# Gated cross-attention on one Trainium2 core: the moves of the maxima's high part issued from ScalarE's queue

## The chip, the cores and the metric

The kernel runs on one core of one Trainium2 chip. The metric is the device time in microseconds (us) of one execution.
## The reference

For 32 batches of 128 rows of 1024 numbers: layer norm of x, projections to queries (from x) and to keys and values (from a second input), attention with a softmax over the keys, an output projection, a gated residual, a second layer norm, and a router of 64 experts of which the best 8 are kept.

```python
qh, kh, vh = (interfere(proj(...)) for each)     # 64 heads of 16 numbers
scores = jnp.einsum('bhqdm,bhkdm->bhqkm', qh, kh) / math.sqrt(dk)
weights = jax.nn.softmax(scores, axis=3)
out = jnp.einsum('bhqkm,bhkdm->bhqdm', weights, vh)
x = x + jnp.tanh(g_xattn[0]) * (out @ Wo.T + bo)
logits = layernorm(x) @ router_weight.T + router_bias
topk_w, topk_idx = jax.lax.top_k(softmax(logits), 8)
x = x + jnp.tanh(g_ffn[0]) * (layernorm(x) * sum(topk_w) + mix of expert_bias)
```

## The kernel before

Three stages run one after the other. Two of them project keys with values, and queries, and write them to memory as a high and a low part. The third, the attention stage, takes about half of the time (from 1,292 us on), and all of the change lies in it.

The attention stage handles a batch in 16 units of 4 heads. Four units make a quarter (`NQ` = 4 quarters, `UQ` = 4 units). Each engine has a program of its own, written out as steps, one step for each unit, and step u of every engine does what is due then for several batches at once (a table `AT` gives the step of each part). Six batches stand unrolled at the start, 24 run in a hardware loop, two and the tail stand unrolled at the end.

For each unit PE computes scores into `pS` (`score`), DVE takes their maxima into `nmax`, and nine steps later PE computes the transposed scores again with the maxima subtracted (`shift`, into `pT`), which ACT turns into exponentials (`probT`). The subtraction is done by the matmul itself: the operand `qp` of a quarter has 96 rows of queries and, below these, four rows that hold the negated maxima, two of their high part and two of their low part. These four rows come about once a quarter, at the steps 4n + 5:

- PE turns `nmax` into `pR` (`turn_m`).
- ACT copies 16 rows of `pR` into `mT_hi`, rounded (`split_m`, semaphore `m_hi`).
- DVE subtracts and writes the rest, `mT_lo` (semaphore `m_lo`).
- Four DMAs of 4 KB, two of the high part and two of the low part, move `mT` into the four rows of `qp` (`place_maxima`); they count up `m_in[n]`, on which `shift` waits with the first unit of the quarter, four steps later.

At the same steps 4n + 5 PE also weighs an earlier quarter's values (`weigh`, into `pO`), ACT copies `pO` to `outT` (`copy_out`), and at the next step PE turns `outT` back (`turn_out`, into `pR`), after a wait on that copy:

```python
pe.wait_ge(out_copied, b * NQ + n + 1)
```

ACT's step writes, for each n in turn, `copy_out` of quarter n and then `split_m` of quarter n. Since the two that fall in the same step belong to different quarters (`copy_out` of quarter 2 falls together with `split_m` of quarter 0 of the next batch), the order on ACT differs: in the steps of `split_m` for quarters 0 and 1 the split stands first and the copy behind it, in those for quarters 2 and 3 the copy stands first.

SP issues every load. Its order is written by hand (`batch`): for each quarter nine loads of queries and keys (`load_quarter`, three of `qp` and six of `kbd`), which may start when the last `shift` of that quarter in the batch before is done, then `place_maxima` of the quarter two further back, and in between one load of values (`vn`), one of x (`xr`) and one store of the result. PE's `score` waits at the first unit of each quarter for the nine loads.

Of the kernel before, what the change touches and what calls it, by code (L numbers as in the profile page):

```python
# [15 lines left out]
F32 = mybir.dt.float32  # L16
# [20 lines left out]
def wait(engine, semaphore, value):  # L37

    if not (isinstance(value, int) and value <= 0):
        engine.wait_ge(semaphore, value)  # L40
# [546 lines left out]
def attention_output_stage(nc, k, q_hi, q_lo, k_hi, k_lo, v, x, out):  # L587
# [9 lines left out]
    UB = 2 * KC  # L597
    UH = HE // 2
    QC = 2
    NQ = KC // QC  # L600
    UQ = UB // NQ
    SR = 3 * PR
# [3 lines left out]
    HALF = PAIRS * QC  # L606
# [43 lines left out]
    with ExitStack() as ctx:  # L650
        def sb(name, shape, dt=F32):
            return ctx.enter_context(nc.sbuf_tensor(f"at_{name}", shape, dt))
# [4 lines left out]
        def sem(name):  # L657
            return nc.alloc_semaphore(f"at_{name}")

        qp = [sb(f"qp{n}", [QR, PAIRS, QC, P], F32R) for n in range(NQ)]  # L660
# [4 lines left out]
        mT = [[sb(f"mT{n}_{part}", [2 * PAIRS * QC, P], F32R) for part in ("hi", "lo")] for n in range(2)]  # L665
# [33 lines left out]
        m_in = [sem(f"m_in{n}") for n in range(NQ)]  # L699
# [5 lines left out]
        m_turned, m_hi, m_lo = sem("m_turned"), sem("m_hi"), sem("m_lo")  # L705
        shifted, exped, summed = sem("shifted"), sem("exped"), sem("summed")
# [49 lines left out]
        @block.sync  # L756
        def _(sp):
            def load_quarter(b, n):
                if isinstance(b, int) and b == 0:
                    sp.wait_ge(zeroed, n + 1)  # L760
                wait(sp, shifted, (b - 1) * UB + (n + 1) * UQ)
                cols = slice(n * QC * P, (n + 1) * QC * P)
                for j, q in enumerate((q_hi, q_lo, q_hi)):
                    sp.dma_start(qp[n][j * PR:(j + 1) * PR, :, :, :].bitcast(F32).rearrange("r q c t -> r q (c t)"),  # L764
                                 q[b].rearrange("(q r) n -> r q n", r=PR)[:, :, cols]).then_inc(qk_in[n], 16)
                for j, kk in enumerate((k_hi, k_hi, k_lo)):
                    for a in range(2):
                        r = j * PR + a * DK
                        sp.dma_start(kbd[n][r:r + DK, a, :, :, :].bitcast(F32).rearrange("r q c t -> r q (c t)"),  # L769
                                     kk[b].rearrange("(q r) n -> r q n", r=PR)[a * DK:(a + 1) * DK, :, cols]).then_inc(qk_in[n], 16)  # L770

            def place_maxima(b, n):

                sp.wait_ge(m_lo, b * NQ + n + 1)
                for part in range(2):
                    for a in range(2):
                        r = SR + 2 * part + a
                        sp.dma_start(qp[n][r:r + 1, :, :, :].bitcast(F32).rearrange("a q c t -> a (q c t)"),  # L778
                                     mT[n % 2][part][a * HALF:(a + 1) * HALF, :].bitcast(F32)).then_inc(m_in[n], 16)

            def load_x(b, s):
                wait(sp, scaled, b - 1)
                sp.dma_start(xr[s][:, :], x[b]).then_inc(x_in[s], 16)  # L783

            def store(b, s):
                sp.wait_ge(final_done, (b + 1) * halves)
                sp.dma_start(out[b], xn[s][:, :]).then_inc(stored[s], 16)

            def batch(b, s):

                attend = not isinstance(b, int) or b < B
                for n in range(NQ):
                    if attend:
                        load_quarter(b, n)
                    if attend and n == 0:
                        wait(sp, v_filled, FILLS * b)
                        sp.dma_start(vn[:, :], v[bass.ds(b * S, S), :]).then_inc(v_in, 16)  # L797
                    before = n < 2
                    if not (isinstance(b, int) and not 0 <= b - before < B):
                        place_maxima(b - before, (n - 2) % NQ)  # L800
                    if n == 0 and not (isinstance(b, int) and not 0 <= b - 2 < B):
                        load_x(b - 2, s)
                    if n == 2 and not (isinstance(b, int) and not 0 <= b - 4 < B):
                        store(b - 4, s)

            for b in range(ROUND * PEELED):
                batch(b, b % 2)
            with sp.Fori(PEELED, B // ROUND) as i:
                for s in range(2):
                    batch(i * ROUND + s, s)  # L810
            for b in range(B, B + 4):
                batch(b, b % 2)
            for s in range(2):
                sp.wait_ge(stored[s], 16 * (B // 2))
# [160 lines left out]
        @block.scalar  # L975
        def _(act):
            def exponentials(U, u, b, s):

                act.wait_ge(shifted, U + 1)
                wait(act, summed, U - RING + 1)  # L980
                nc.scalar.activation(probT[u % RING][:, :, :], pT[u % 2][:, :, :], ACT.Exp).then_inc(exped, 1)  # L981

            def split_m(b, n):

                act.wait_ge(m_turned, b * NQ + n + 1)
                if not (isinstance(b, int) and b == 0 and n < 2):
                    act.wait_ge(m_in[(n - 2) % NQ], (b + n // 2) * (16 * MOVES))
                nc.scalar.activation(mT[n % 2][0][:, :], pR[0:2 * PAIRS * QC, 0, :], ACT.Copy).then_inc(m_hi, 1)

            def copy_out(b, n):  # L990

                act.wait_ge(summed, b * UB + (n + 1) * UQ)
                wait(act, out_turned, b * NQ + n - 1)
                nc.scalar.activation(outT[n % 2][:, :, :], pO[:, :, :], ACT.Copy).then_inc(out_copied, 1)

            def take_att(b, s, n):

                act.wait_ge(att_turned, b * NQ + n + 1)
                if n == 0:
                    wait(act, projected, (b - 1) * 2)  # L1000
                nc.scalar.activation(att[s][0][:, n * QC:(n + 1) * QC, :], pR[:, 0:QC, :], ACT.Copy).then_inc(att_hi, 1)

            def copy_n(b, h):
                act.wait_ge(n_turned, b * 2 + h + 1)
                if h == 0:
                    wait(act, lt_done, b)
                nc.scalar.activation(xnT[:, CH * h:CH * (h + 1), :], pZ[:, :].rearrange("p (c t) -> p c t", t=P),
                                     ACT.Copy).then_inc(n_copied, 1)

            def copy_lt(b):  # L1010
                act.wait_ge(lt_done, b + 1)
                wait(act, l_turned, b)
                nc.scalar.activation(logitT[:, :], pZ[:, 0:P], ACT.Copy).then_inc(lt_copied, 1)

            def router_exponentials(b):
                act.wait_ge(neg_max, b + 1)
                nc.scalar.activation(expo[:, :], logit[:, 1, :], ACT.Exp, bias=neg_top[:, 0:1],
                                     accum_out=exp_sum[:, 0:1]).then_inc(router_exp, 1)

            def copy_w(b):  # L1020
                act.wait_ge(w_turned, b + 1)
                wait(act, mixed, 2 * b)
                nc.scalar.activation(wT[:, :], pZ[:, 0:P], ACT.Copy).then_inc(w_copied, 1)

            def step(i, u):
                for n in range(NQ):
                    if d := due(i, u, AT["turn_att"][n]):
                        take_att(*d, n)
                for h in range(halves):
                    if d := due(i, u, AT["copy_n"][h]):  # L1030
                        copy_n(d[0], h)
                if d := due(i, u, AT["copy_lt"]):
                    copy_lt(d[0])
                if d := due(i, u, AT["copy_w"]):
                    copy_w(d[0])
                if d := unit_due(i, u, T_LAG):
                    exponentials(*d)
                if d := due(i, u, AT["exp"]):
                    router_exponentials(d[0])
                for n in range(NQ):  # L1040
                    if d := due(i, u, AT["copy_out"][n]):
                        copy_out(d[0], n)
                    if d := due(i, u, AT["turn_m"][n]):
                        split_m(d[0], n)

            rounds(act, step)
# [263 lines left out]
```

## Time and profile before

| | us |
|---|---|
| median of 3 runs | 2472.15 |
| lowest and highest of them | 2471.71, 2478.36 |
| the profiled execution: its own time | 2478.18 |
| its span, first to last instruction | 2476.4 |
| attention stage, from the first load | about 1,184 |
| PE busy in the span | 2311.6 (93%) |
| ACT busy in the span | 723.1 (29%) |

The granted clock of TensorE is 0.968 of full speed over the span. A row of the timeline gives start, duration, engine, line, operation, what is written and read, and in brackets the idle time of that engine ahead of it with what ended it. DMA rows of SPq and ACTq tell how long the queue was held by the issue, not how long the transfer took.

### The profile page before, as it was taken

The numbers are of one execution on the slowest core, as the hardware profiler recorded it, in microseconds if no ns is written. First come the engines' busy times: TensorE is split into PE (matmuls) and PEld (weight loads), VectorE is DVE, ScalarE is ACT, GpSimd is POOL, SyncE is SP. The second block draws the span as 40 slices with busy tenths as digits, with TensorE's granted clock in tenths as the row PEclk, the third lists the DMA queues.
The fourth block names the chain that finished last, engine by engine and source line by source line (L and its number), as shares of the span: only waits on it lengthen the run. The fifth ranks groups of instructions, "written<-read, shape, count | busy, mean of one in ns | idle before, by whom it ended". The sixth has DMA issues, their size and how long they took to land. (4 is left out here: it accounts for less than half of the span.)

```text
span 2476.4 us, 49313 instructions
## 1 busy us (share of the span) xinstructions
PE 2311.6 (93%) x17708; PEld 1998.0 (81%) x17708; DVE 1151.2 (46%) x2462; ACT 723.1 (29%) x1476; POOL 171.8 (7%) x272
## 2 busy tenths in 40 slices
PE   5999999999999599999947999999999999999997
PEld 4899999999999578888836777788888888888885
DVE  4222122112111434434254666766676666766664
ACT  3111111011011211211123444444444444444442
POOL 0000000000000000000010111011101111111101
PEclk9999999999999899999966999999999999999998
DMA  4222222222221423334244455555555555555541
GB/s 137 89 100 86 85 101 85 84 102 85 82 104 69 145 74 139 137 116 156 102 149 118 122 140 133 134 133 134 141 134 133 144 139 142 130 140 135 140 113 52
DMA packets 196802, 289.93 MB, mean 117 GB/s; under 512 B 32560, under 2 KB 134960, under 8 KB 196720
## 3 DMA queue, kind: packets, MB, share of 16 engines
q1 hardware_dynamic: 196192, 287.45, 40.0%
q10 hardware_dynamic: 528, 1.34, 0.2%
q8 instruction: 56, 0.92, 0.2%
q14 instruction: 26, 0.21, 0.0%
HBM read 185.92 MB, written 100.66 MB: 116 GB/s over the span
## 5 line engine op out<-in xcount | busy, mean ns | idle before, releaser
L1108 DVE TENSOR_REDUCE at_nmax<-at_pS 128x4 f32<-128x512 f32 x512 | 350.1, 685 | 171.7 <-PE at_pS L825 170.8
L981 ACT ACTIVATE at_probT<-at_pT 128x512 f32<-128x512 f32 x512 | 305.8, 597 | 218.0 <-PE at_pT L849 208.1
L849 PE MATMUL at_pT<-at_qp,at_kbd 100*128 100x128 f32 x2048 | 306.5, 273 | 6.6 <-DMA at_qp<-at_mT_lo 6.6
L825 PE MATMUL at_pS<-at_kbd,at_qp 96*128 96x256 f32 x1024 | 245.0, 322 | 60.8 <-DMA at_kbd<-k_lo 57.3
L849 PEld LDWEIGHTS at_pT<-at_qp,at_kbd 100*128 100x128 f32 x2048 | 278.7, 195 | 9.5 <-DMA at_qp<-at_mT_lo 8.0
L825 PEld LDWEIGHTS at_pS<-at_kbd,at_qp 96*128 96x128 f32 x1024 | 175.6, 203 | 113.9 <-issue 48.9
L281 ACT ACTIVATE kv_st_hi<-kv_pO,kv_bias_t 128x256 fp32r<-128x256 f32 x128 | 60.9, 476 | 630.4 <-PE kv_pO L445 630.4
L355 DVE SCALAR_TENSOR_TENSOR kv_st_lo<-kv_pO,kv_bias_t,kv_st_hi 128x256 fp32r<-128x256 f32 x128 | 62.1, 485 | 297.2 <-ACT kv_st_hi L281 297.2
L373 DVE TENSOR_TENSOR kv_st_n<-kv_pO,kv_bias_n 128x512 f32<-128x512 f32 x64 | 44.3, 692 | 299.5 <-PE kv_pO L455 299.5
L897 PE MATMUL at_pY<-wo_hi,at_att_hi 128*128 128x512 f32 x512 | 147.5, 410 | 1.2 <-DVE at_xr L1138 1.2
L445 PE MATMUL kv_pO<-kv_actT_hi,kv_w_hi 128*128 128x256 f32 x1024 | 146.0, 285 | 1.5 <-DVE kv_actT_lo L348 1.5
L897 PE MATMUL at_pY<-wo_lo,at_att_hi 128*128 128x512 f32 x512 | 146.8, 409 | 0.0
L897 PE MATMUL at_pY<-wo_hi,at_att_lo 128*128 128x512 f32 x512 | 146.7, 408 | 0.0
L445 PE MATMUL kv_pO<-kv_actT_hi,kv_w_lo 128*128 128x256 f32 x1024 | 143.7, 283 | 0.0
L445 PE MATMUL kv_pO<-kv_actT_lo,kv_w_hi 128*128 128x256 f32 x1024 | 143.6, 283 | 0.0
L864 PE MATMUL at_pO<-at_probT,at_va 128*17 128x128 f32 x4096 | 141.0, 280 | 0.0
L445 PEld LDWEIGHTS kv_pO<-kv_actT_hi,kv_w_hi 128*128 128x128 f32 x1024 | 132.5, 191 | 2.9 <-DVE kv_actT_lo L348 1.7
L281 ACT ACTIVATE q_st_hi<-q_pO,q_bias_t 128x512 fp32r<-128x512 f32 x64 | 44.1, 689 | 306.3 <-PE q_pO L445 306.3
L445 PE MATMUL q_pO<-q_actT_hi,q_w_hi 128*128 128x512 f32 x512 | 131.3, 399 | 1.4 <-DVE q_actT_lo L348 1.4
L355 DVE SCALAR_TENSOR_TENSOR q_st_lo<-q_pO,q_bias_t,q_st_hi 128x512 fp32r<-128x512 f32 x64 | 48.0, 750 | 181.7 <-ACT q_st_hi L281 181.7
L445 PEld LDWEIGHTS kv_pO<-kv_actT_hi,kv_w_lo 128*128 128x128 f32 x1024 | 132.1, 192 | 0.0
L445 PEld LDWEIGHTS kv_pO<-kv_actT_lo,kv_w_hi 128*128 128x128 f32 x1024 | 131.9, 191 | 0.0
(135 smaller groups left out, 3612.0 us busy)
## 6 DMA issues: line engine op xcount, KB each, us to landing
at_qp<-q_hi SPq DMA_DIRECT2D x256, 128.0 KB, 3.0
at_kbd<-k_hi SPq DMA_DIRECT2D x512, 64.0 KB, 3.0
kv_x<-in_ctx_dram SPq DMA_DIRECT2D x32, 512.0 KB, 4.2
k_hi<-kv_st_hi SPq DMA_DIRECT2D x32, 512.0 KB, 2.8
k_lo<-kv_st_lo SPq DMA_DIRECT2D x32, 512.0 KB, 3.7
v_rows<-kv_st_n SPq DMA_DIRECT2D x32, 512.0 KB, 2.7
q_x<-in_x_dram SPq DMA_DIRECT2D x32, 512.0 KB, 8.1
q_hi<-q_st_hi SPq DMA_DIRECT2D x16, 1024.0 KB, 4.4
```

The costliest lines, as they stand in the source:

```text
L281: nc.scalar.activation(st_hi[h][:, :, c % CH, :].bitcast(F32R), pO[c % OB][:, 0:group].rearrange("p (b t) -> p b t", t=P), ACT.Identity, b ...
L355: nc.vector.scalar_tensor_tensor(out=st_lo[h][:, :, c % CH, :].bitcast(F32R), in0=pO[c % OB][:, 0:group].rearrange("p (b t) -> p b t", t=P ...
L373: nc.vector.tensor_tensor(st_n[t][:, h * BANK:(h + 1) * BANK], pO[j % OB][:, :], bias_n[:, h * BANK:(h + 1) * BANK], ALU.add).then_inc(res ...
L445: last = nc.tensor.matmul(pO[c % OB][:, 0:group], w_parts[0][a][:, kc, c * P:(c + 1) * P], actT[s][b][:, kc, :], start=(n == 0 and kc == 0 ...
L825: last = nc.tensor.matmul(pS[u % 2][:, 2 * j:2 * j + 2, :], qp[n][0:SR, q, c, :], kbd[n][0:SR, :, q, c, :], start=True, stop=True)
L849: last = nc.tensor.matmul(pT[u % 2][:, h, :], kbd[n][:, a, q, c, :], qp[n][:, q, c, :], start=True, stop=True)
L864: last = nc.tensor.matmul(pO[h * VW:h * VW + VC, g, :], va[s][:, u * UH + h, :], probT[u % RING][:, h, :], start=True, stop=True)
L897: last = nc.tensor.matmul(pY[:, :], att[s][a][:, kc, :], k.wo_parts[c][:, kc, h * BANK:(h + 1) * BANK], start=(n == 0), stop=(n == TERMS - 1))
L981: nc.scalar.activation(probT[u % RING][:, :, :], pT[u % 2][:, :, :], ACT.Exp).then_inc(exped, 1)
L1108: nc.vector.tensor_reduce(by_head[:, half * 2:half * 2 + 2, :, c], pS[u % 2][:, :, :].rearrange("p (j a) k -> p j a k", a=2), AX.X, ALU.ma ...
```

## The change

`place_maxima` on SP keeps the two moves of the low part. The two moves of the high part are issued by ACT, in `split_m`, right behind the copy that makes the high part. ACT first waits for that copy to be complete (`m_hi`) and for the earlier user of these rows (`shifted`).

```diff
@@ place_maxima, SP
                 sp.wait_ge(m_lo, b * NQ + n + 1)
-                for part in range(2):
-                    for a in range(2):
-                        r = SR + 2 * part + a
-                        sp.dma_start(qp[n][r:r + 1, :, :, :].bitcast(F32).rearrange("a q c t -> a (q c t)"),
-                                     mT[n % 2][part][a * HALF:(a + 1) * HALF, :].bitcast(F32)).then_inc(m_in[n], 16)
+                for a in range(2):
+                    r = SR + 2 + a
+                    sp.dma_start(qp[n][r:r + 1, :, :, :].bitcast(F32).rearrange("a q c t -> a (q c t)"),
+                                 mT[n % 2][1][a * HALF:(a + 1) * HALF, :].bitcast(F32)).then_inc(m_in[n], 16)
@@ split_m, ACT
                 nc.scalar.activation(mT[n % 2][0][:, :], pR[0:2 * PAIRS * QC, 0, :], ACT.Copy).then_inc(m_hi, 1)
 
+                act.wait_ge(m_hi, b * NQ + n + 1)
+                wait(act, shifted, (b - 1) * UB + (n + 1) * UQ)
+                for a in range(2):
+                    r = SR + a
+                    act.dma_start(qp[n][r:r + 1, :, :, :].bitcast(F32).rearrange("a q c t -> a (q c t)"),
+                                  mT[n % 2][0][a * HALF:(a + 1) * HALF, :].bitcast(F32)).then_inc(m_in[n], 16)
```

ACT's queue in the loop, at the split for quarter 0, before: the split (`at_mT_hi`), the copy of the weighed values (`at_outT`), the exponential of the next step (`at_probT`).

```order
L985 ISA
L988 ACTIVATE at_mT_hi<-at_pR 16x128 [waits at_m_in2,at_m_turned]
L992 REGISTER_ALU
L994 ACTIVATE at_outT<-at_pO 128x512 [waits at_out_turned,at_summed]
L979 REGISTER_ALU
L981 ACTIVATE at_probT<-at_pT 128x512 [waits at_summed,at_shifted]
```

The same place of the changed kernel, whose lines are numbered anew:

```order
L984 ISA
L987 ACTIVATE at_mT_hi<-at_pR 16x128 [waits at_m_in2,at_m_turned]
L40 REGISTER_ALU [waits at_m_hi]
L993 DMA at_qp<-at_mT_hi 1x8x128 [waits at_shifted]
L993 DMA at_qp<-at_mT_hi 1x8x128
L998 REGISTER_ALU
L1000 ACTIVATE at_outT<-at_pO 128x512 [waits at_out_turned,at_summed]
L978 REGISTER_ALU
L40 REGISTER_ALU [waits at_shifted]
L980 ACTIVATE at_probT<-at_pT 128x512 [waits at_summed]
```

A wait on ACT's own copy and two DMA issues now stand between the split and the copy of the weighed values.

SP's queue in the loop, from the last loads of quarter 0 to the first of quarter 1, before:

```order
L769 DMA at_kbd<-k_lo 16x4x256 x2
L40 REGISTER_ALU
L797 ISA [waits at_v_filled]
L797 DMA at_vn<-v_rows 128x1024
L774 ISA
L778 DMA at_qp<-at_mT_hi 1x8x128 [waits at_m_lo]
L778 DMA at_qp<-at_mT_hi 1x8x128
L778 DMA at_qp<-at_mT_lo 1x8x128 x2
L40 REGISTER_ALU
L783 ISA [waits at_scaled]
L783 DMA at_xr<-in_x_dram 128x1024
```

And in the changed kernel:

```order
L769 DMA at_kbd<-k_lo 16x4x256 x2
L40 REGISTER_ALU
L796 ISA [waits at_v_filled]
L796 DMA at_vn<-v_rows 128x1024
L774 ISA
L777 DMA at_qp<-at_mT_lo 1x8x128 [waits at_m_lo]
L777 DMA at_qp<-at_mT_lo 1x8x128
L40 REGISTER_ALU
L782 ISA [waits at_scaled]
L782 DMA at_xr<-in_x_dram 128x1024
```

Two issues of the four are gone from SP's queue here, as they are behind the loads of each of the other quarters.

## Rows read from the trace of the kernel before

**Rows 1.** The chain that ended last, 1700 to 1760 us: start, us, what.

```profile
1706.85 0.04 SPq L764
...
1719.40 4.37 DMA at_kbd<-k_lo
...
1741.31 0.05 SPq L764
```

**Rows 2.** Timeline of SP, 1700 to 1745 us.

```profile
1711.90 1.35 SPq L778 DMA_DIRECT2D at_qp<-at_mT_hi  x2
1713.30 1.31 SPq L778 DMA_DIRECT2D at_qp<-at_mT_lo  x2
1715.01 0.35 SPq L783 DMA_DIRECT2D at_xr<-in_x_dram  x1
1715.64 0.33 SPq L764 DMA_DIRECT2D at_qp<-q_hi  x1
...
1718.94 0.85 SPq L769 DMA_DIRECT2D at_kbd<-k_lo  x2
```

**Rows 3.** Timeline of PE, 1704 to 1742 us.

```profile
1713.67 0.64 PE L849 MATMUL at_pT<-at_qp,at_kbd 100*128 100x128 f32 x4
...
1721.72 1.15 PE L897 MATMUL at_pY<-wo_hi,at_att_lo 128*128 128x512 f32 x4
1723.90 0.50 PE L825 MATMUL at_pS<-at_kbd,at_qp 96*128 96x256 f32 x2 [1.03 <-DMA at_kbd<-k_lo]
...
1728.60 1.15 PE L897 MATMUL at_pY<-wo_hi,at_att_hi 128*128 128x512 f32 x4
1729.59 0.60 PE L877 MATMUL at_pR<-ident,at_outT 128*128 128x128 f32 x4
```

**Rows 4.** Timeline of ACT, 1700 to 1745 us.

```profile
1709.12 0.60 ACT L994 ACTIVATE at_outT<-at_pO 128x512 f32<-128x512 f32 x1 [0.51 <-PE at_pO L864]
1709.62 0.25 ACT L988 ACTIVATE at_mT_hi<-at_pR 16x128 fp32r<-16x128 f32 x1
...
1728.16 0.27 ACT L988 ACTIVATE at_mT_hi<-at_pR 16x128 fp32r<-16x128 f32 x1 [0.58 <-PE at_pR L837]
1728.34 0.57 ACT L994 ACTIVATE at_outT<-at_pO 128x512 f32<-128x512 f32 x1
1728.88 0.60 ACT L981 ACTIVATE at_probT<-at_pT 128x512 f32<-128x512 f32 x1
```

**Rows 5.** PE's waits, 1500 to 2300 us: total us, times, longest.

```profile
PE at_pS L825 <- DMA at_kbd<-k_lo: 28.8, 41, 1.7
```

**Rows 6.** PE's waits, 1290 to 1500 us.

```profile
PE at_pS L825 <- DMA at_kbd<-k_lo: 24.1, 15, 12.0
```

**Rows 7.** Busy shares by stretch: PE, PEld, DVE, ACT, POOL, clock, DMA share, GB/s.

```profile
1714.00:1716.00 2.00, 2.00 (x14) 1.67 (x14) 0.97 (x4) 1.22 (x3) 0.40 (x1) 1.00 0.09 20
1716.00:1722.00 6.00, 6.00 (x66) 5.08 (x67) 2.68 (x6) 2.90 (x6) 2.37 (x5) 1.00 1.02 211
```

**Rows 8.** Line 875, PE's wait for the copy, 1728 to 1730 us.

```profile
L875 PEldq ALU_OP  x1: 32/32/32, 1728.9 to 1728.9; - x1
```

**Rows 9.** Timeline of all engines in the unrolled start, 1337.6 to 1339 us.

```profile
1337.64 0.27 ACT L988 ACTIVATE at_mT_hi<-at_pR 16x128 fp32r<-16x128 f32 x1 [0.66 <-PE at_pR L837]
...
1337.82 0.57 ACT L994 ACTIVATE at_outT<-at_pO 128x512 f32<-128x512 f32 x1
1337.94 0.28 DVE L1114 TENSOR_TENSOR at_mT_lo<-at_pR,at_mT_hi 16x128 fp32r<-16x128 f32 x1 [1.93 <-ACT at_mT_hi L988]
...
1338.44 0.66 PE L877 MATMUL at_pR<-ident,at_outT 128*128 128x128 f32 x4 [0.20 <-ACT at_outT L994]
```

**Rows 10.** Line 778, the moves on SP: count, duration ns min/median/max.

```profile
L778 SPq DMA_DIRECT2D at_qp<-at_mT_hi x256: 634/640/803, 1306.8 to 2420.0; - x128
```

**Rows 11.** Timeline of ACT's queue ahead of the attention stage, 1240 to 1262 us.

```profile
1256.37 0.40 ACTq L526 DMA_DIRECT2D ow_bo_row<-in_L_xattn_bo_dram  x1
...
1257.99 1.30 ACTq L530 DMA_DIRECT2D ow_ebias<-n_L_ffn_expert_bias_dram  x2
```

## The prediction, made before the change was run

> **What bounds the kernel now.** I read the chain of waits first, then the timelines of SP, PE and ACT over one batch, then the waits of PE, and last the rows that price an issue and the end of a wait.
>
> The chain repeats with each batch. It goes from SP's first load of a batch at 1706.85 us to the same place at 1741.31, which is 34.46 us, and in every batch it runs along SP's queue into the last key load of quarter 1, whose transfer takes 4.37 us after its issue [rows 1]. PE is the engine that everything else feeds: it has one hole in the batch shown, 1.03 us ahead of a `score` that waits for that key load [rows 3]. From 1500 to 2300 us, 23 batches, PE waits for key loads 41 times and 28.8 us in all, 1.25 us a batch [rows 5]. So two things set the time: PE's own order of work (34.46 less 1.25, about 33 us of a batch), and what holds PE up. The question is how much of such waiting the change takes away and how much it makes.
>
> ACT is not at its limit, but where PE waits for it the room is small. In the step of the split for quarter 0, ACT makes the split at 1728.16 to 1728.43, starts the copy of `pO` at 1728.34 and ends it at 1728.91 [rows 4]. PE starts turning that copy at 1729.59, when its four projection matmuls are through [rows 3]. PE's queue, though, already stood at the wait for the copy: it was released at 1728.9, the moment the copy ended [rows 8]. What covers the copy is only the projection that PE had still to work off, 0.68 us from the end of the copy to the first turning matmul.
>
> **What the change removes from SP.** Two of four issues go from each quarter. The pair of the high part holds SP for 1.35 us and a gap of 0.05, so 1.40 us [rows 2]. For quarter 1 this is what is late: behind the moves SP issues the load of x at 1715.01 and the first load of quarter 1 at 1715.64 [rows 2]. The x load may go 1.40 us earlier. The loads of quarter 1 may not start before the `shift` that frees their buffer, which ends at 1713.67 + 0.64 = 1714.31 [rows 3], so they start about 1.1 us earlier, with SP then waiting for PE as it does for the other quarters. The transfers have room to follow: the DMA engines are full from 1716 to 1722 (share 1.02), but nearly idle for the two microseconds before (0.09) [rows 7]. The load lands 1.1 to 1.4 us earlier, against a hole of 1.03. I count 1.2 us a batch as won (the 1.25 above, less a little for waits at quarter 0, whose loads stand ahead of any move and do not come earlier), and 30 batches: 36 us. The bounds are 0, if the transfers do not follow, and 45: the 28.8, the 24.1 of the start [rows 6] less its one wait of 12.0 for the very first loads, and 1.25 us for each of the three batches after 2300 us.
>
> The moves themselves lose nothing by the split between two queues. The high part leaves right behind its copy instead of behind SP's loads, and the low part leaves 1.40 us earlier.
>
> **What the change adds to ACT.** Per quarter ACT waits for its own split, issues two DMAs, and only then goes on. The trace of before shows no move issued by ACT, and no wait of ACT for itself.
>
> The wait for `m_hi`: DVE waits for the same semaphore and starts 0.03 us after the split ends (1337.64 + 0.27 = 1337.91, DVE at 1337.94) [rows 9]. I take 0.03. The second wait, for `shifted`, is for a unit that was done nine steps earlier, and costs nothing.
>
> One issue: the very same move on SP holds the queue for 634 to 803 ns, 640 in the middle [rows 10]. ACT's own issues, of other shapes and sizes, are 0.40 to 0.65 us [rows 11]. I take SP's price, since the shape of the transfer is the same: 1.35 for the pair with its gap. The bounds are 0.40 and 0.80 for each.
>
> After the second issue ACT must still fetch the next instruction: 0.10, an estimate between the 0.05 gap of back-to-back issues and the 0.40 from the last move to the x load, where register instructions stand between (1714.61 to 1715.01) [rows 2].
>
> So ACT is free again 0.03 + 1.35 + 0.10 = 1.48 us after the split ends. What is queued behind it, and who waits for that:
>
> - Splits for quarters 2 and 3: the copy of `pO` stands ahead of the split (1709.12, then 1709.62) [rows 4] and is not touched. Behind stands an exponential, which ends about 1.5 us late. PE needs it two units later, some 4 us, so this costs nothing.
> - Splits for quarters 0 and 1: the copy of `pO` stands behind. It starts at 1728.43 + 1.48 = 1729.91 instead of 1728.34, that is 1.57 us late. The exponential behind it is late as well, and again PE needs it only two units later.
>
> **What that costs PE.** The copy's end moves by 1.57 us. Of the 0.68 us between it and PE's turning matmul, a part is what PE needs anyway once released. In the unrolled start, with PE idle at this very wait, the first turning matmul starts 0.05 us after the copy ends (1337.82 + 0.57 = 1338.39, matmul at 1338.44) [rows 9]. In the loop PE's queue computes wait values in registers between the wait and the weights, so it needs longer, at most 0.68. I take 0.40, between the two and past the middle. The slack is then 0.28 and the hole in PE 1.57 - 0.28 = 1.29 us, twice a batch. Nothing can fill it, since PE works in order. Of 32 batches the last has no split behind which its copies could stand, so 62 holes: 80 us. The bounds: 62 x 0.96 = 60 with 0.05, 62 x 1.57 = 97 with 0.68. With issues at 0.40 the copy is 1.08 late (0.03 + 0.86 + 0.10 and the 0.09 by which it overlapped the split), the hole 0.80, 50 us; at 0.80 it is 1.88 late, the hole 1.60, 99 us.
>
> The hole at quarter 1's split lies between the release of quarter 3's loads and their use, so it also covers what PE waits there now; that is part of the 36 us.
>
> **The sum.** 80 - 36 = 44 us on the profiled execution's 2478.18, which is 2522. That execution is 0.24% above the median of the runs, so I scale: 2472.15 x (1 + 44 / 2478.18) = 2516 us, 1.8% slower.
>
> **The rivals.**
>
> *The relief of SP decides (faster).* PE's holes are then under 36 / 62 = 0.58 us each, which needs the copy under 0.86 us late, so two issues with their gap in 0.64 us, about 0.3 each. For it speaks that loads of 32 or 128 rows are issued on SP in 0.33 to 0.35 us [rows 2]; against it that no issue of a move is under 634 ns [rows 10] and none of ACT's under 0.40 [rows 11]. If ACT were not held at all, the time is 2472.15 - 36 = 2436. The Trainium skill has a rule that points here, in the same page under "Issuing engines are not separate DMA queues": spreading DMAs over engines saves the sequencer's time of issue, usually small beside the transfer. I give this 0.12.
>
> *ACT issues cheaply, but not for nothing.* At 0.40 each: 50 - 36 = +14 on the profile, 2486 us. ACT's first row speaks for it [rows 11], the shape against. 0.11, and 0.04 that with a little less it comes out within 0.3%.
>
> *The loads do not come earlier.* With the DMA engines full for 6 us [rows 7], quarter 1 might land when it does now; or the two queues, issuing at the same time in all four quarters (ACT's issues fall beside SP's last key loads), hold each other up. Then the gain is 0 and the cost 80: 2552. Against it stands the idle stretch ahead. 0.11.
>
> The forecast, a hole of 0.9 to 1.6 us twice a batch and most of SP's gain, has 0.62.
>
> **How the numbers follow.** 0.3% is about what a measurement of this kernel can tell from no change, 7 us. Faster 0.12, the first rival. Same 0.05, from the lower edge of the cheap issue. Slower 0.83. The range reaches from the cheap issue, 2486, to no gain with the full cost, 2552; it leaves out the faster rival and what is beyond both bounds, some 0.2 together. The likeliest case holds most of the chance, so no second range stands beside it.
>
> **What would show it.** In the changed profile ACT's queue has 256 issues of about 0.64 us, two behind each split. In the steps of the splits for quarters 0 and 1 the copy of `pO` starts about 1.5 us after the split ends, and PE's L877 matmul there shows a new wait for ACT of about 1 us or more, 62 times; at quarters 2 and 3 none. The wait of `score` for key loads falls from 1.25 us a batch to a few tenths, and the batch grows from 34.5 to about 36 us. I am wrong if ACT's issues are near 0.3 us, if PE shows no wait ahead of L877, or if `score` waits as long as before.

## The result, and the profile after

The change makes the kernel slower: 2494.27 us in the median of five runs (2490.59 to 2497.74) against 2471.71 of the kernel before (2470.23 to 2478.36, five runs). The ratio is 1.0087 with a 95% interval of 1.0069 to 1.0104, which is 17 to 26 us. The forecast was 2516, with the right sign and about twice the size. The profiled execution of the changed kernel has a span of 2492.5 us.

The chain that ended last has moved from SP to PE. Its first line on the page, shares by engine, now has ACT's queue in it:

```profile
PE 32%; SPq 5%; DMA 4%; ACTq 3%; issue 2%; ACT 2%; DVE 0%; POOL 0%; POOLq 0%; DVEq 0%
```

ACT's issues cost what SP's did. The row of the moves on ACT, ns min/median/max (SP's in [rows 10]):

```profile
L993 ACTq DMA_DIRECT2D at_qp<-at_mT_hi x256: 627/636/1239, 1307.1 to 2437.8; - x128
```

ACT's timeline at the split for quarter 0, which answers to the last rows of [rows 4]:

```profile
1767.28 0.27 ACT L987 ACTIVATE at_mT_hi<-at_pR 16x128 fp32r<-16x128 f32 x1 [0.66 <-PE at_pR L836]
1767.58 1.30 ACTq L993 DMA_DIRECT2D at_qp<-at_mT_hi  x2
1769.06 0.60 ACT L1000 ACTIVATE at_outT<-at_pO 128x512 f32<-128x512 f32 x1 [1.51 <-issue]
```

The split ends at 1767.55 and the copy of `pO` starts 1.51 us later; with the 0.09 by which it used to overlap the split it is 1.60 us late. PE at the same place, which answers to the projection and turning rows of [rows 3]:

```profile
1767.71 1.14 PE L896 MATMUL at_pY<-wo_hi,at_att_hi 128*128 128x512 f32 x4
1769.79 0.65 PE L876 MATMUL at_pR<-ident,at_outT 128*128 128x128 f32 x4 [0.93 <-ACT at_outT L1000]
```

From the first projection matmul to the first turning one it is 2.08 us, where it was 0.99: a hole of 1.09. The copy ends at 1769.66 and PE starts 0.13 later. From 1500 to 2300 us PE's waits are now (total, times, longest), against [rows 5]:

```profile
PE at_pR L876 <- ACT at_outT L1000: 41.1, 44, 1.0
PE at_pS L824 <- DMA at_kbd<-k_lo: 6.6, 18, 1.0
```

So the wait of `score` for key loads has gone from 28.8 us to 6.6, and a new one of 41.1 has come, two to a batch. SP at the place of [rows 2]:

```profile
1752.31 1.35 SPq L777 DMA_DIRECT2D at_qp<-at_mT_lo  x2
1753.86 0.35 SPq L782 DMA_DIRECT2D at_xr<-in_x_dram  x1
1755.04 0.33 SPq L764 DMA_DIRECT2D at_qp<-q_hi  x1
```

Between the x load, which ends at 1754.21, and quarter 1's first load at 1755.04 SP now has room: it waits for the `shift` that frees the buffer. PE's rows behind it, where `score` of quarter 1 used to wait:

```profile
1762.13 1.15 PE L896 MATMUL at_pY<-wo_hi,at_att_lo 128*128 128x512 f32 x4
1763.11 0.40 PE L824 MATMUL at_pS<-at_kbd,at_qp 96*128 96x256 f32 x2
```

0.98 us from start to start, where it was 2.18 [rows 3]. The hole there was 1.20 us, of which the view of waits had shown 1.03.

Over the whole stage the page has this group of turning matmuls (busy us, mean ns | idle ahead, releaser):

```profile
L876 PE MATMUL at_pR<-ident,at_outT 128*128 128x128 f32 x512 | 80.2, 279 | 57.2 <-ACT at_outT L1000 57.0
```

### The profile page after: what moved, and what is told of

It is laid out like the page before. It is cut to its first block and busy times, and to the rows that moved or that the text cites. A ratio compares the mean times of both kernels' runs of the same rounds, so it can differ in the third digit from the quotient of the medians.

```text
span 2492.5 us, 49437 instructions
## 1 busy us (share of the span) xinstructions
PE 2304.9 (92%) x17708; PEld 1991.5 (80%) x17708; DVE 1155.2 (46%) x2462; ACT 727.4 (29%) x1476; POOL 171.4 (7%) x272
## 5 line engine op out<-in xcount | busy, mean ns | idle before, releaser
L824 PE MATMUL at_pS<-at_kbd,at_qp 96*128 96x256 f32 x1024 | 239.5, 317 | 32.8 <-DMA at_kbd<-k_lo 29.6
L876 PE MATMUL at_pR<-ident,at_outT 128*128 128x128 f32 x512 | 80.2, 279 | 57.2 <-ACT at_outT L1000 57.0
L876 PEld LDWEIGHTS at_pR<-ident,at_outT 128*128 128x128 f32 x512 | 58.9, 141 | 92.5 <-issue 66.0
```

Source lines behind the costliest of these rows:

```text
L824: last = nc.tensor.matmul(pS[u % 2][:, 2 * j:2 * j + 2, :], qp[n][0:SR, q, c, :], kbd[n][0:SR, :, q, c, :], start=True, stop=True)
L876: last = nc.tensor.transpose(pR[:, g, :], outT[n % 2][:, g, :], k.ident[:, :])
```

## The experiments

Theory A: the change wins by relieving SP and loses because the copy of `pO`, for which PE waits, stands behind two issues. A hole of PE is the copy's delay less a slack, which is what the copy may be late before PE stands still. Theory B: any hold of ACT of this length costs, or the two queues hold each other up. Ratios are to the kernel before on the same chip (medians 2477.39 for the first four, 2472.01 for the last two).

| run | what it does | us | ratio, 95% interval |
|---|---|---|---|
| e1 | both high moves from ACT, behind the copy | 2436.39 | 0.9833 (0.9804 to 0.9862) |
| e2 | high moves left out | 2428.65 | 0.9802 (0.9767 to 0.9837) |
| e3 | SP as before, ACT issues two spare moves | 2536.52 | 1.0220 (1.0183 to 1.0257) |
| e4 | one high move on ACT, one on SP | 2468.77 | 0.9974 (0.9957 to 0.9991) |
| e5 | ACT waits for its split, issues nothing | 2471.62 | 0.9998 (0.9977 to 1.0018) |
| e6 | all four moves from ACT, behind the copy | 2439.52 | 0.9868 (0.9840 to 0.9895) |

**e1, the moves behind the copy.**

```diff
@@ split_m ends with the copy into mT_hi; the rest becomes move_hi
+            def move_hi(b, n):
+                act.wait_ge(m_hi, b * NQ + n + 1)
...
                     if d := due(i, u, AT["turn_m"][n]):
                         split_m(d[0], n)
+                for n in range(NQ):
+                    if d := due(i, u, AT["turn_m"][n]):
+                        move_hi(d[0], n)
```

> ACT issues the two high moves behind the copy of pO instead of between the split and that copy; SP's queue is as in the change. Theory A (the change loses only because the copy that PE waits for stands behind the issues): PE's waits ahead of L877's matmuls go to nothing, the 62 holes of about 1.1 us (68 us) are gone, SP's relief stays; 2494 - 68 = about 2426 us, between 2415 and 2440, faster than before. Theory B (any hold of ACT of about 1.4 us per quarter delays the exponentials, or the two queues issuing side by side hold each other up): the time stays near 2490, at best 2475.

Measured 2436.39, 1.7% faster than before. PE's wait ahead of the turning matmuls is gone. Its row from 1500 to 2300 us:

```profile
L876 PE MATMUL at_pR<-ident,at_outT 128*128 128x128 f32 x384 | 57.4, 272 | 0.0
```

Theory A holds, B falls: the same issues from the same queue cost little one place further down, some 8 us against e2, which leaves them out, and the intervals of the two overlap. Over 18 batches of the loop (the 9th to the 26th), from first `score` to first `score`, a batch takes 35.75 us in the change and 33.51 in e1. The 2.24 us between them are about what two holes of 1.09 make, 2.18. ACT's rows show why the hold is even shorter there:

```profile
1779.45 0.27 ACT L987 ACTIVATE at_mT_hi<-at_pR 16x128 fp32r<-16x128 f32 x1 [0.58 <-PE at_pR L836]
1779.63 0.57 ACT L1001 ACTIVATE at_outT<-at_pO 128x512 f32<-128x512 f32 x1
1779.82 1.29 ACTq L994 DMA_DIRECT2D at_qp<-at_mT_hi  x2
```

The issue starts at 1779.82 while the copy still runs, to 1780.20: ACT's queue issues beside the engine's work, so the engine is not always idle while its queue issues, and only what stands behind the issues is held up.

**e2, SP's relief by itself.**

```diff
-    MOVES = 4
+    MOVES = 2
@@ split_m, ACT: the waits and the two issues of the change are left out
```

DVE clears the four rows once, ahead of the stage's first batch. The transfers of the high part are gone with their issues, so this is SP's relief and what those transfers cost, if anything.

> The high part is not moved at all (its rows of qp stay zero, so the subtracted maxima are only the low part), SP issues the two low moves, ACT issues nothing: SP's relief by itself. If the relief is what the changed trace suggests, 1.56 us a batch, 47 us: 2425 us. If it is the 36 us of the prediction: 2436. If the loads are bound by the DMA engines: 2465 to 2472.

Measured a ratio of 0.9802, 49 us (40 to 58), close to the 47 from the changed trace and above the 36 of the prediction. PE's groups before, and then in e2, show where the rest was:

```profile
L849 PE MATMUL at_pT<-at_qp,at_kbd 100*128 100x128 f32 x2048 | 306.5, 273 | 6.6 <-DMA at_qp<-at_mT_lo 6.6
L825 PE MATMUL at_pS<-at_kbd,at_qp 96*128 96x256 f32 x1024 | 245.0, 322 | 60.8 <-DMA at_kbd<-k_lo 57.3
```

```profile
L849 PE MATMUL at_pT<-at_qp,at_kbd 100*128 100x128 f32 x2048 | 304.0, 272 | 1.9 <-DMA at_qp<-at_mT_lo 1.9
L825 PE MATMUL at_pS<-at_kbd,at_qp 96*128 96x256 f32 x1024 | 241.1, 319 | 33.8 <-DMA at_kbd<-k_lo 26.3 <-DVE at_nmax L1108 6.8
```

Waits of 4.7 us for `mT_lo` and of 31.0 for `kbd` are gone, 36 in all. That this is the prediction's figure is in part luck: it had not counted the 4.7, and from 1500 to 2300 us the waits for `kbd` fall by 1.0 us a batch (28.8 to 5.8), where it had 1.2. New waits for DVE (6.8, before 2.5) take 4.3 back, so PE stands still for 32 us less.

PE's busy time fell too, from 2311.6 to 2294.2 us, with the same matmuls, which makes up the 49. The clock does not explain it: from 1500 to 2300 us TensorE's granted clock is 1.00, its upper level of 2.4 GHz, in both runs, and there PE is busy for 102.0 ns a matmul before (769.90 us, 7545 matmuls) and 100.7 in e2 (793.54, 7883). The wait at quarter 1 shows a part of it. Before, it cost PE more than the 1.03 of the view: the projection ahead of it ends at 1722.87 and `score` starts at 1723.90 [rows 3], where in the change `score` starts 0.17 before the projection's end, and the group behind `score` (`pR` from `attq`) starts 0.33 after it instead of 0.24. From the projection to this group it is 2.51 us (1721.72 to 1724.23), and 1.22 in the change (1762.13 to 1763.35): the wait cost 1.29, so 0.26 lies outside it. Over the stage e2 has 38 such waits less (24, before 62), which would be 10 of the 17 us, an estimate from this one place. Where the others went is not shown.

**e3, ACT's hold by itself.**

```diff
@@ the kernel before, qp with spare rows; split_m, ACT
+                act.wait_ge(m_hi, b * NQ + n + 1)
...
+                for a in range(2):
+                    r = QR + a        # a spare row of qp
+                    act.dma_start(qp[n][r:r + 1, ...], mT[n % 2][0][...]).then_inc(m_spare[n], 16)
```

> SP issues all four moves as before; ACT in addition issues the same two high moves into spare rows, at the place where the change has them: ACT's hold by itself. Theory A: 62 holes of 1.1 us, 68 us, less about 10 us of waits for quarter 3's loads that the holes cover: about 2530 us, 2515 to 2545. If cost and gain cannot be told apart so (the holes matter only together with the new order on SP): under 2505.

Measured a ratio of 1.0220, 55 us over before, where 58 was expected. With e2's gain the two parts give 55 - 49 = 6 us, where the change costs 17 to 26. They share something: before, PE waits ahead of quarter 3's first `score` in 10 of the same 18 batches, 0.24 us a batch or some 7 us in all, and in e3 not once. So in e3 the holes cover these waits, and e2 counts them as won too, but in the change they can be won once only. What is left, 4 to 13 us, is no more than the intervals of e2 and e3 allow, 9 us to either side each. In the profiled execution of e3 TensorE's mean granted clock is 0.93 to 0.97 in four stretches of 100 us, so its holes are not measured.

**e4, one move.**

```diff
@@ place_maxima, SP
-                for a in range(2):
-                    r = SR + 2 + a
+                for part, a in ((0, 1), (1, 0), (1, 1)):
+                    r = SR + 2 * part + a
@@ split_m, ACT
-                for a in range(2):
+                for a in range(1):
```

> One of the two high moves on ACT at the place of the change, the other back on SP. Theory A says that a hole is the copy's delay less a slack of 0.55 us (0.67 from copy to matmul less 0.13 to restart): delay 0.03 + 0.64 + 0.14 + 0.09 = 0.90, hole 0.35, 62 holes 22 us; SP is 0.70 us earlier, which wins about 1.0 us a batch, 30 us: about 2464 us, 2456 to 2472. With the 0.40 that the prediction took for the restart the hole would be 0.62 and the time 2480. If cost and gain both go by the number of moves: half of the change's, 2483.

Measured a ratio of 0.9974, 6 us faster (2 to 11), as theory A had it (2464 against 2471.71) and not half of the change's loss (2483). ACT and PE at the split for quarter 0:

```profile
1721.04 0.27 ACT L987 ACTIVATE at_mT_hi<-at_pR 16x128 fp32r<-16x128 f32 x1 [0.58 <-PE at_pR L836]
1721.41 0.64 ACTq L993 DMA_DIRECT2D at_qp<-at_mT_hi  x1
1722.22 0.60 ACT L1000 ACTIVATE at_outT<-at_pO 128x512 f32<-128x512 f32 x1 [0.92 <-PE at_pT L848]
```

```profile
1721.47 1.14 PE L896 MATMUL at_pY<-wo_hi,at_att_hi 128*128 128x512 f32 x4
1722.95 0.65 PE L876 MATMUL at_pR<-ident,at_outT 128*128 128x128 f32 x4 [0.33 <-ACT at_outT L1000]
```

The copy is 0.91 + 0.09 = 1.00 us late, PE restarts 0.13 after its end (1722.82), and the hole is 1.48 - 0.99 = 0.49. In the change it was 1.60 late for a hole of 1.09. The slack is 0.51 both times: a hole is the delay less 0.51. This hole is one of e4's longer ones; the median of its 46 from 1500 to 2300 us is 0.41, with the copy 0.93 late.

**e5, the wait alone.**

```diff
@@ the kernel before; split_m, ACT
                 nc.scalar.activation(mT[n % 2][0][:, :], pR[0:2 * PAIRS * QC, 0, :], ACT.Copy).then_inc(m_hi, 1)
+                act.wait_ge(m_hi, b * NQ + n + 1)
```

> The kernel before, with ACT waiting for its own split (the change's wait for m_hi) but issuing nothing; all four moves stay on SP. Theory A: the copy of pO starts about 0.2 us later, less than the slack of 0.5 us that three runs show, so PE has no hole and the time is that of before within 0.3%. Rival: draining ACT for the wait costs PE something too, 0.2 us at each of 62 places or 128 exponentials: 12 to 25 us more.

Measured a ratio of 0.9998. The wait by itself costs nothing, since the delay that it makes is less than the slack: one split ends at 1700.35 and the copy behind it starts at 1700.51, 0.16 us after it and no longer 0.09 before its end. So the copy is 0.25 late, against a slack of 0.51.

**e6, all four moves.**

```diff
@@ move_hi of e1, ACT
+                for part in range(2):
+                    if part:
+                        act.wait_ge(m_lo, b * NQ + n + 1)
@@ batch, SP
-                    place_maxima(b - before, (n - 2) % NQ)
```

> All four moves from ACT, behind the copy of pO (the low ones after a wait for m_lo); SP issues only loads and the store. Theory A with its two parts: SP's relief is already spent, since quarter 1's loads then wait for PE and not for SP, so little more is won (0 to 5 us against the version with two moves behind the copy); ACT is held for about 2.8 us per quarter, and the exponential behind the issues ends later than PE needs it at quarters 0 and 1, holes of 0.3 us in front of a shift matmul, 20 us: about 2453 us, 2440 to 2470. If SP's issue time were still the limit: 2405 to 2420.

Measured a ratio of 0.9868, beside 0.9833 for e1. The intervals overlap, and the first half of the expectation holds: SP free of all moves brings nothing more that can be measured. The second half misses: no hole came from the late exponential (2453 expected). PE's groups for `shift` show 1.8 us of such waits in all:

```profile
L846 PE MATMUL at_pT<-at_qp,at_kbd 100*128 100x128 f32 x2048 | 304.6, 272 | 5.7 <-DMA at_qp<-at_mT_lo 3.7 <-ACT at_probT L978 1.8
```

Why the exponential came in time is not shown. The issues begin beside the running copy, as in e1, which is one thing that the expectation had left out.

## Why the prediction was wrong

**The bound and the mechanism** were right. At the splits for quarters 0 and 1 the copy of `pO` stands behind the issues, PE waits for it twice a batch (44 times in the 22 batches from 1500 to 2300 us) and not four times, and 62 times in the stage, as the prediction counted. SP then waits for PE: 200.8 us from 1500 to 2300 us, before 76.5. e1 shows it by moving the issues alone. What failed is the size of two terms of the sum: PE's restart, and with it the cost, and the gain.

**ACT's price** was right: 0.64 us an issue, 1.51 us from the end of the split to the copy where 1.48 was worked out. The price went with the shape of the move, not with the queue: 640 ns in the middle on SP, 636 on ACT, where SP's loads of other shapes take 0.32 to 0.39. The rule of the Trainium skill, "DMA: Bandwidth & Descriptors", section "Why a DMA increments its semaphore by 16 and not by 1", agrees with it: the issuing sequencer writes the rest of the count for a move that runs on fewer than 16 DMA engines. That this writing makes the difference, no run here shows.

**The restart of PE failed.** "I take 0.40, between the two and past the middle" should have been 0.13. That the loop needs longer than the unrolled start, as I argued, is so, but by 0.08 us only (0.13, and 0.05 in the start of the changed kernel too). That put the slack at 0.28 where it is 0.51, and the hole at 1.29 where it is 1.09. At 62 holes the cost is 68 us and not 80. (The lower bound was misadded as well: with 0.05 the hole is 1.57 - 0.63 = 0.94 and the cost 58, not 0.96 and 60.) Of the two bounds, 0.05 and 0.68, the lower one came from PE idle at this wait, which is the state that the change makes; the upper one was measured with PE busy, when the restart does not show.

**The gain was too small.** "I count 1.2 us a batch as won" counted idle time as the view of waits gives it, 36 us. e2 won 49 us in time, with 32 less of idle time and 17 less of busy time. The wait at quarter 1 is the example: 1.03 in the view, 1.29 to the start of the group behind.

With both terms as measured, 68 - 49 = 19 us, inside the interval of 17 to 26. e1 divides it another way, with the moves still made: 41 us won by e1 and 63 lost between e1 and the change (ratios 0.9833 and 1.0087), with some 8 us to either side of each, so the gain is 41 to 49 and the cost 63 to 68. Both errors, 12 to 17 us on the cost and 5 to 13 on the gain, point the same way, so nothing evened them out and the forecast loss came out about twice too large.

**The rivals.** That SP's relief decides fell, since it needs holes under 0.58 us. It comes true in e4, whose hole is 0.49. That the loads do not come earlier fell: the wait went from 28.8 to 6.6 us. That the two queues hold each other up is seen, but small. The last pair of quarter 0's key loads holds SP for 0.84 us before (from 1710.30), and for 1.03 in the change (from 1750.49), where ACT issues from 1750.07 to 1751.36. From 1500 to 2300 us the nine loads of quarter 0 take 4.36 us in the median, before 4.12. Those of the other quarters take 4.13 to 4.18, before 4.13 to 4.42, and ACT's issues keep their 0.64.

## What to carry to other kernels

Moving an issue to another engine's queue moves its hold too, so look at what stands behind it there and who waits for that: the same two issues cost 63 to 68 us ahead of a copy that TensorE waits for, and little behind it. Price a new wait by the delay less the slack, and take the restart from a place where the waiting engine was idle. Price a removed wait from start to start in the timeline, since the idle time of a view leaves out the overlap that is lost beside the wait (here 1.29 us against 1.03).

## What the runs showed of the hardware

ACT's queue issues DMAs while the engine still computes: the first issue starts 0.19 us after the copy's start (1779.63 and 1779.82), and the copy runs 0.57. A wait for the engine's own result takes this overlap away: in the change the first issue starts at 1767.58, 0.03 us after the split that it waits for. And releasing a matmul that waits for ACT takes 0.13 us in the loop (1769.66 to 1769.79).
